# An LSTM step in a four-layer kernel: float32 state and low half formed per half, and two waits in the other order

## The chip, the cores and the metric

The kernel runs on all 8 cores of one Trainium2 chip. Each core works on its own inputs and writes its own part of the output; two cores share one of four batches. The metric is the device time in microseconds of the slowest core; lower is better.

## What is computed

The reference adds four layers to `x` (4 batches, 512 tokens, 256 features), each a conditioning followed by a mixture of experts. Cut to what matters here, the second conditioning is an LSTM over the 512 tokens of a batch, whose state at a token needs the state at the token before:

```python
def step(carry, xp_t):                       # 512 times, state of 256 values
    prev_h, prev_c = carry
    h_bar = xp_t + prev_h @ Wh               # 256 x 1024
    i, f, o = sigmoid of three quarters of h_bar; g = tanh of the fourth
    next_c = f * prev_c + i * g
    next_h = o * jnp.tanh(next_c)
    return ((next_h, next_c), next_h)

x = x + _L0_ffn_ref(_L0_cond_ref(x, ...), ...)   # 8 experts, top 2
x = x + _L1_ffn_ref(_L1_cond_ref(x, ...), ...)   # the LSTM, then 2 shared and 8 routed experts
x = x + _L2_ffn_ref(_L2_cond_ref(x, ...), ...)
x = x + _L3_ffn_ref(_L3_cond_ref(x, ...), ...)
```

## The kernel before

Every product is made of float16 pairs: a float32 value is split into a high half (its float16 rounding) and a low half (what is left), and a product is the sum of low by high, high by low and high by high. Both cores of a batch run all 512 steps of the LSTM. Each engine has its instruction order written out by hand: `step(t)` gives an engine's part of LSTM step t, and everything else (layer 0 for the tokens ahead, the splitting of expert weights into halves, the expert layers of tokens whose states are known) is cut into pieces by a plan and put between the steps, so each engine runs `step(t)`, then its pieces of the slot, then `step(t+1)`. Tokens are taken in three windows (0 to 230, 230 to 386, 386 to 512); the expert layers of one window run in the slots of the next, and those of the last window after the LSTM has ended.

The state of 256 values lies as 128 partitions by 2 columns; a column is a "half" c (0 or 1). One step goes through the engines as follows.

- TensorE (`step`, L1394 to L1409): three small matmuls L1396 put the input's part into the PSUM banks `LGA`, `LGB` and `LGO` (gates of half 0, gates of half 1, output gate). Then the low products L1383 (weights' low half by the state's high half) of state half 0 wait for `l_hi[0]`, those of state half 1 for `l_hi[1]`; the high products L1388 (weights' high half by the state's high and low halves together) wait for `l_lo`, once. `LGA` and `LGB` come first, `LGO` last. A helper makes each product, so L1383 and L1388 stand for all of them.
- VectorE (L856 to L858): three reduces L857 add the columns of each bank.
- ScalarE (L602 to L611): tanh of the gates, L606 for each half, L608 for the output gate (it writes `TOG`, semaphore `l_gate[2]`); later the tanh of the cell, L611, per half (`TC`, semaphore `l_tanh[c]`).
- VectorE (L860 to L872): L862 forms the cell `DC` per half. Then L865 waits for the output gate, L867 for the cell's tanh; L868 writes the state's high half `h16` per half c; L869 writes the float32 state into `HT` for both halves at once; L871 waits for it and subtracts to form both low halves (`l_lo`); L872 makes the next step's cell term.

L1323 is VectorE's part in splitting expert weights, L1454 the helper of all products that are not the LSTM's.

Of the kernel before, what the change touches and what calls it, by code (L numbers as in the profile page):

```python
# [9 lines left out]
ALU = mybir.AluOpType  # L10
# [10 lines left out]
C = D // P  # L21
# [238 lines left out]
def adaln_lstm_moe(nc, a, out, split):  # L260
    with ExitStack() as ctx:
        def sb(name, shape, dt=F32):
            return ctx.enter_context(nc.sbuf_tensor(name, shape, dt))

        def sem(name):
            return ctx.enter_context(nc.semaphore(name))
# [65 lines left out]
        TOG, WORK, DC, TC = (sb(n, [P, w]) for n, w in (("TOG", C), ("WORK", 2 * C), ("DC", C), ("TC", C)))  # L332
# [26 lines left out]
        p_in, p_out, hb_full, hs_tanh, n_row = (sem(n) for n in ("p_in", "p_out", "hb_full", "hs_tanh", "n_row"))  # L359
        out_row, st_out, x2_hi, x2_lo = (sem(n) for n in ("out_row", "st_out", "x2_hi", "x2_lo"))  # L360
        l_pre, l_sum, l_gate = ([sem(f"{n}{x}") for x in "abo"] for n in ("l_pre", "l_sum", "l_gate"))
        l_cell, l_tanh, l_hi = ([sem(f"{n}{x}") for x in "ab"] for n in ("l_cell", "l_tanh", "l_hi"))
        l_h, l_lo = sem("l_h"), sem("l_lo")

        V, A_, PE, G = nc.vector, nc.scalar, nc.tensor, nc.gpsimd
        block = ctx.enter_context(nc.Block())
# [7 lines left out]
        def tmp(name, n, i=0):  # L374
            return TMP[[t for t, _ in TMPW].index(name)][:, i:i + n]
# [24 lines left out]
        def d_at(part, stage, i=0):  # L400
            return D_AT[part, stage, i]
# [172 lines left out]
        def _(act):  # L574
# [60 lines left out]
            def first(part, n, slot):  # L635
                def tanh0(_):
                    act.wait_ge(g_diff, diffs(part, 1))
                    A_.activation(SM[0:n, 21:22], SM[0:n, 20:21], ACT.Tanh, scale=0.5).then_inc(g_tanh, 1)

                def xp(pos, stage="xp"):  # L640
                    m, (lo, hi) = GATE_AT[pos], tokens(part, stage)
                    act.wait_ge(d_fill, d_at(part, stage, pos) + 1)
                    A_.activation(xp_view(part, stage, pos, 0), dbank(part, stage, pos)[:, 0:hi - lo], ACT.Identity,
                                  bias=LB0[:, m:m + 1]).then_inc(d_hi, 1)

                run(part, slot, {
                    "xT": lambda _: hi(part, "xT", QH[:, 0:C * n], C * n),
                    "y0T": lambda _: hi(part, "y0T", ZH[:, 0:C * n], C * n, IS),
                    "tanh0": tanh0,
                    "h0T": lambda i: hi(part, "h0T", KH[:, i * C * n:(i + 1) * C * n], C * n, i=i),  # L650
                    "x1T": lambda _: hi(part, "x1T", XH[:, 0:C * n], C * n),
                    "xp": xp,
                    "xq": lambda pos: xp(pos, "xq"),
                })
# [121 lines left out]
        def _(dve):  # L776
            def done(sem_):
                V.drain().then_inc(sem_, 1)
# [18 lines left out]
            V.drain().then_inc(l_hi[0], 1)  # L797
            V.drain().then_inc(l_hi[1], 1)
            V.tensor_tensor(h0v[:, :, 1], HF0[:, :], h0v[:, :, 0], ALU.subtract)
            done(l_lo)  # L800
            dve.wait_ge(s_lnp, 1)
            V.tensor_scalar(LNX[:, :], LNX[:, :], SM[0:1, 0:1], SM[0:1, 2:3], ALU.subtract, ALU.mult)
            done(s_ln)
# [44 lines left out]
            def step(t):  # L848
                n = t + 1
                q = sum(t >= hi for _, hi in WINDOWS)  # L850
                width = HT_W[q]
                hv = HT[q % 2][:, 0:C * width].rearrange("p (c s) -> p c s", c=C)[:, :, t - WINDOWS[q][0]]
                h16 = H16[n % 2][:, :].rearrange("p (c v) -> p c v", v=2)

                for (bank, _, m), ready, summed in zip(GATES3, l_pre, l_sum):
                    dve.wait_ge(ready, n)  # L856
                    V.tensor_reduce(bank[:, 8:8 + m], bank[:, 0:2 * m].rearrange("p (m v) -> p m v", v=2), AX.X,  # L857
                                    ALU.add).then_inc(summed, 1)  # L858

                for c in range(C):  # L860
                    dve.wait_ge(l_gate[c], n)
                    V.scalar_tensor_tensor(WORK[:, 2 * c:2 * c + 2], TG[:, 4 * c:4 * c + 2], 1.0, TG[:, 4 * c + 2:4 * c + 4],  # L862
                                           ALU.add, ALU.mult, accum_out=DC[:, c:c + 1]).then_inc(l_cell[c], 1)

                dve.wait_ge(l_gate[2], n)  # L865
                for c in range(C):
                    dve.wait_ge(l_tanh[c], n)  # L867
                    V.scalar_tensor_tensor(h16[:, c, 0:1], TOG[:, c:c + 1], 1.0, TC[:, c:c + 1], ALU.add, ALU.mult).then_inc(l_hi[c], 1)  # L868
                V.scalar_tensor_tensor(hv, TOG[:, :], 1.0, TC[:, :], ALU.add, ALU.mult).then_inc(l_h, 1)  # L869
                dve.wait_ge(l_h, n)  # L870
                V.tensor_tensor(h16[:, :, 1], hv, h16[:, :, 0], ALU.subtract).then_inc(l_lo, 1)  # L871
                V.tensor_scalar(CS, DC[:, :], 0.5, None, ALU.mult)  # L872

            def hi_done(part, stage, i=0):
# [435 lines left out]
            for k in range(2 * NEW * UPS + 1):  # L1310
# [8 lines left out]
                if k:  # L1319
# [3 lines left out]
                    ins = V.scalar_tensor_tensor(lo_, src, gain, hi, ALU.mult, ALU.subtract)  # L1323
# [7 lines left out]
        def _(pe):  # L1331
# [11 lines left out]
            for c in range(C):  # L1343
                ins = PE.transpose(LGA[:, c:c + 1], LNX[0:1, c * P:(c + 1) * P], IDF[0:1, 0:1])
# [3 lines left out]
            for w in range(2):  # L1348
                for m in range(C):
                    for c in range(C):  # L1350
                        ins = PE.matmul(LGB[:, w * C + m:w * C + m + 1], tmp("w1_3" if w else "w1_0", P, c * D + m * P),
                                        HC[:, w * C + c:w * C + c + 1], start=c == 0, stop=c == C - 1)
            ins.then_inc(s_hc, 1)
            def factor(w3, row_, src, part=None):

                c, rr = divmod(row_, R)
                o = ((C if w3 else 0) + c) * R * R + rr * R
                at, w = (0, 512) if part is None else (part * 256, 256)
                return PE.matmul(AP_[1][0:R, at:at + w], HD[:, o:o + R], src[:, at:at + w],
                                 start=row_ == 0, stop=row_ == C * R - 1 and at + w == 512)  # L1360
# [8 lines left out]
            def step(t):  # L1369
                n = t + 1  # L1370
                h = H16[t % 2]
                if t % P == 0 or t == AHEAD:

                    pe.wait_ge(d_free, d_at(*((("tile", 1), "xq") if t == AHEAD else (("tile", t // P), "xp")), GC - 1) + 1)

                def wh(w, c, pos):
                    m = GATE_AT[pos]
                    o = OFF["Wh_ifo"] + c * 768 + m * P if m < 6 else OFF["Wh_g"] + c * 256 + (m - 6) * P
                    return w[:, o:o + P]

                def low(bank, at, m, c):
                    for k in range(m):
                        ins = PE.matmul(bank[:, 2 * k:2 * k + 1], wh(WL, c, at + k), h[:, 2 * c:2 * c + 1], start=False, stop=False)  # L1383
                    return ins

                def high(bank, at, m, c):
                    for k in range(m):
                        ins = PE.matmul(bank[:, 2 * k:2 * k + 2], wh(WH, c, at + k), h[:, 2 * c:2 * c + 2],  # L1388
                                        start=False, stop=c == C - 1 and k == m - 1)
                    return ins  # L1390

                for (bank, at, m), read in zip(GATES3, l_gate):
                    if t:
                        pe.wait_ge(read, t)  # L1394
                    o = t * 2 * GC + 2 * at
                    PE.matmul(bank[:, 0:2 * m], IDH[:, :], XP[:, o:o + 2 * m], start=True, stop=False)  # L1396

                for c in range(C):
                    pe.wait_ge(l_hi[c], n)
                    for gates in GATES3[0:2]:  # L1400
                        low(*gates, c)
                pe.wait_ge(l_lo, n)
                for gates, ready in zip(GATES3[0:2], l_pre):
                    high(*gates, 0)
                    high(*gates, 1).then_inc(ready, 1)
                for c in range(C):
                    low(*GATES3[2], c)
                high(*GATES3[2], 0)
                high(*GATES3[2], 1).then_inc(l_pre[2], 1)  # L1409
# [331 lines left out]
            for i in range(FUNITS):  # L1741
                r, _ = ring("factor", i)
                pe.wait_ge(raw_in[r], 16)
                for half in range(2):
                    ins = factor(0, 2 * i + half, RAW[r][:, half * 512:(half + 1) * 512])
# [25 lines left out]
            for q in range(NQ):  # L1771
                for i in range(4):
                    o = i * NOWN + OWN_AT[q]
                    ins = PE.matmul(AP_[0][0:OWN[q], q:q + 1], EQT[:, o:o + OWN[q]], EQB[:, i:i + 1], start=i == 0, stop=i == 3)
# [3 lines left out]
            for k in range(2 * NEW * UPS + 1):  # L1778
# [8 lines left out]
                if part < 2 and k < 2 * NEW * UPS:  # L1787
# [3 lines left out]
                    if row_:  # L1791
                        ins = factor(w3 + 1, row_, HALF[h % 2], part)
# [110 lines left out]
def build(nc, arrays):  # L1903
    a = {k: nc.dram_tensor(f"in_{k}", v.shape, mybir.dt.from_np(v.dtype), kind="ExternalInput").ap()
         for k, v in arrays.items()}
    out = nc.dram_tensor("out_0", (NOWN, D), F32, kind="ExternalOutput").ap()
    split = nc.dram_tensor("split_weights", (NEW, 2, P, 2 * HW), F16, kind="Internal").ap()
    adaln_lstm_moe(nc, a, out, split)
# [16 lines left out]
```

## Time and profile before

| | |
|---|---|
| time before, median of 3 runs | 1235.88 us (1229.38 to 1242.98) |
| the profiled execution, its own time | 1225.76 us |
| span of its slowest core | 1223.3 us (all cores: 1214.4 to 1223.3) |
| busy: TensorE matmul, weight load, VectorE, ScalarE | 87%, 74%, 70%, 47% of the span |
| LSTM steps | 512 |

The profile is that of one execution. "PE" is TensorE's matmul, "PEld" its weight load, "DVE" VectorE, "ACT" ScalarE, "SP" the DMA queue. L868 is line 868 of the kernel. Instructions of one engine overlap: one can start before the last has ended, and the view of the order of time merges neighbours of one line (x2, x3) into one row with their common time. In the chain of waits, "issue" is time in which an engine waited for nothing that the profile shows, and a "q" behind an engine (DVEq) is its sequencer.

### The profile page before, as it was taken

The numbers are of one execution on the slowest core, as the hardware profiler recorded it, in microseconds if no ns is written. First come the engines' busy times: TensorE is split into PE (matmuls) and PEld (weight loads), VectorE is DVE, ScalarE is ACT, GpSimd is POOL, SyncE is SP. The second block draws the span as 40 slices with busy tenths as digits, with TensorE's granted clock in tenths as the row PEclk, the third lists the DMA queues.
The fourth block names the chain that finished last, engine by engine and source line by source line (L and its number), as shares of the span: only waits on it lengthen the run. The fifth ranks groups of instructions, "written<-read, shape, count | busy, mean of one in ns | idle before, by whom it ended". The sixth has DMA issues, their size and how long they took to land.

```text
span 1222.8 us, 56196 instructions; the slowest of 8 cores (1214.4 to 1223.3 us)
## 1 busy us (share of the span) xinstructions
PE 1064.8 (87%) x22268; PEld 901.9 (74%) x22268; DVE 861.8 (70%) x6982; ACT 576.4 (47%) x3189; POOL 11.1 (1%) x26
## 2 busy tenths in 40 slices
PE   6598888898868888888999999998999899997875
PEld 2377777776645555558999999897899898876764
DVE  1677777777767878877777777777777677777445
ACT  2345445334455556555555554333456554333641
POOL 1000000000000000000000000000000000000000
PEclk9555555555555555555555555555555555555787
DMA  8400000000399979957132332101124332110750
GB/s 273 135 3 3 3 3 3 3 3 23 84 261 277 267 227 283 299 196 260 72 140 83 131 137 110 71 4 72 38 109 173 145 144 103 72 72 2 236 183 3
DMA packets 39732, 143.86 MB, mean 118 GB/s; under 512 B 4440, under 2 KB 5096, under 8 KB 31021
## 3 DMA queue, kind: packets, MB, share of 16 engines
q1 hardware_dynamic: 39197, 139.63, 34.3%
q8 instruction: 174, 2.85, 1.0%
q14 instruction: 89, 0.73, 0.2%
q0 software_dynamic: 272, 0.66, 0.2%
HBM read 114.84 MB, written 25.43 MB: 115 GB/s over the span
## 4 chain that ended last, share of the span: by engine, by line
PE 48%; DVE 20%; issue 12%; ACT 9%; DMA 8%; SPq 1%; DVEq 1%; POOL 0%; POOLq 0%
PE DP L1454 11%; DMA EW<-in_factors 6%; PE LGA L1383 6%; PE AP L1454 6%; PE LGA L1388 5%; PE LGB L1388 4%; PE LGB L1383 4%; DVE H L868 4%; ACT TC L611 3%; PE LGO L1388 3%; PE LGO L1383 3%; DVE EW L1323 3%; ACT TG L606 2%; DVE XP L978 2%; ACT TOG L608 2%
## 5 line engine op out<-in xcount | busy, mean ns | idle before, releaser
L606 ACT ACTIVATE TG<-LGA 128x3 f32<-128x3 f32 x512 | 88.3, 173 | 492.8 <-DVE LGA L857 492.4
L1383 PE MATMUL LGA<-H,WL 128*128 128x1 f16 x3072 | 200.7, 167 | 52.5 <-DVE H L868 48.1
L1383 PEld LDWEIGHTS LGA<-H,WL 128*128 128x128 f16 x3072 | 161.4, 105 | 70.8 <-DVE H L868 66.8
L868 DVE SCALAR_TENSOR_TENSOR H<-TOG,TC 128x1 f16<-128x1 f32 x1024 | 119.2, 159 | 120.3 <-ACT TC L611 119.1
L1383 PE MATMUL LGB<-H,WL 128*128 128x1 f16 x3072 | 194.4, 165 | 0.7 <-issue 0.7
L611 ACT ACTIVATE TC<-DC 128x1 f32<-128x1 f32 x1024 | 161.9, 199 | 16.3
L1383 PEld LDWEIGHTS LGB<-H,WL 128*128 128x128 f16 x3072 | 161.3, 104 | 0.8 <-issue 0.8
L1388 PE MATMUL LGA<-H,WH 128*128 128x2 f16 x3072 | 158.8, 167 | 0.9 <-issue 0.3
L1388 PE MATMUL LGB<-H,WH 128*128 128x2 f16 x3072 | 153.1, 165 | 2.4 <-issue 2.4
L1396 PEld LDWEIGHTS LGA<-XP,IDH 128*128 128x128 f16 x512 | 66.9, 131 | 114.0 <-ACT TG L606 84.6
L857 DVE TENSOR_REDUCE LGA<-LGA 128x3 f32<-128x6 f32 x512 | 94.1, 184 | 79.0 <-PE LGA L1388 70.9
L862 DVE SCALAR_TENSOR_TENSOR WORK<-TG 128x2 f32<-128x2 f32 x1024 | 135.4, 157 | 20.2 <-ACT TG L606 6.5
L1454 PE MATMUL AP<-QH,EW 128*128 128x115 f16 (+2 forms) x960 | 125.7, 257 | 7.6 <-issue 7.6
L1454 PE MATMUL DP<-GH,EW 128*128 128x115 f16 (+2 forms) x960 | 124.3, 255 | 3.9 <-issue 3.9
L1388 PE MATMUL LGO<-H,WH 128*128 128x2 f16 x2048 | 125.6, 165 | 1.5 <-issue 1.4
L1383 PE MATMUL LGO<-H,WL 128*128 128x1 f16 x2048 | 125.8, 165 | 0.7 <-issue 0.7
L1388 PEld LDWEIGHTS LGB<-H,WH 128*128 128x128 f16 x3072 | 121.7, 104 | 2.6 <-issue 2.6
L1396 PE MATMUL LGA<-XP,IDH 128*128 128x6 f16 x512 | 102.5, 200 | 24.0 <-ACT TG L606 19.9
L1388 PEld LDWEIGHTS LGA<-H,WH 128*128 128x128 f16 x3072 | 122.1, 105 | 1.8 <-DVE H L871 0.9
L1454 PE MATMUL DP<-GL,EW 128*128 128x115 f16 (+2 forms) x480 | 103.0, 256 | 2.0 <-issue 2.0
L1454 PE MATMUL AP<-QL,EW 128*128 128x115 f16 (+2 forms) x480 | 103.6, 256 | 0.0
L857 DVE TENSOR_REDUCE LGO<-LGO 128x2 f32<-128x4 f32 x512 | 89.7, 175 | 15.3 <-PE LGO L1388 2.7
(283 smaller groups left out, 2642.7 us busy)
## 6 DMA issues: line engine op xcount, KB each, us to landing
EW<-split_weights SPq DMA_DIRECT2D x66, 1024.0 KB, 7.4
EW<-in_stream SPq DMA_DIRECT2D x48, 512.0 KB, 5.8
split_weights<-EW SPq DMA_DIRECT2D x48, 512.0 KB, 7.7
EW<-in_factors SPq DMA_DIRECT2D x32, 256.0 KB, 6.7
EW<-in_factors SPq DMA_DIRECT2D x8, 512.0 KB, 13.9
EW<-in_resident SPq DMA_DIRECT2D x8, 512.0 KB, 13.5
EW<-in_tmpw SPq DMA_DIRECT2D x6, 256.0 KB, 8.8
EW<-in_resident SPq DMA_DIRECT2D x2, 256.0 KB, 13.4
```

The source lines that it names most:

```text
L606: A_.activation(TG[:, 4 * c:4 * c + 3], (LGA, LGB)[c][:, 8:11], ACT.Tanh, scale=1.0 / 128).then_inc(l_gate[c], 1)
L608: A_.activation(TOG[:, :], LGO[:, 8:10], ACT.Tanh, scale=1.0 / 128).then_inc(l_gate[2], 1)
L611: A_.activation(TC[:, c:c + 1], DC[:, c:c + 1], ACT.Tanh, scale=0.5).then_inc(l_tanh[c], 1)
L857: V.tensor_reduce(bank[:, 8:8 + m], bank[:, 0:2 * m].rearrange("p (m v) -> p m v", v=2), AX.X, ALU.add).then_inc(summed, 1)
L862: V.scalar_tensor_tensor(WORK[:, 2 * c:2 * c + 2], TG[:, 4 * c:4 * c + 2], 1.0, TG[:, 4 * c + 2:4 * c + 4], ALU.add, ALU.mult, accum_out=D ...
L868: V.scalar_tensor_tensor(h16[:, c, 0:1], TOG[:, c:c + 1], 1.0, TC[:, c:c + 1], ALU.add, ALU.mult).then_inc(l_hi[c], 1)
L978: V.scalar_tensor_tensor(xp_view(part, stage, pos, 1), dbank(part, stage, pos)[:, 0:to - at], LB0[:, m:m + 1], xp_view(part, stage, pos, 0 ...
L1323: ins = V.scalar_tensor_tensor(lo_, src, gain, hi, ALU.mult, ALU.subtract)
L1383: ins = PE.matmul(bank[:, 2 * k:2 * k + 1], wh(WL, c, at + k), h[:, 2 * c:2 * c + 1], start=False, stop=False)
L1388: ins = PE.matmul(bank[:, 2 * k:2 * k + 2], wh(WH, c, at + k), h[:, 2 * c:2 * c + 2], start=False, stop=c == C - 1 and k == m - 1)
L1396: PE.matmul(bank[:, 0:2 * m], IDH[:, :], XP[:, o:o + 2 * m], start=True, stop=False)
L1454: return PE.matmul(dst, l_, r_, start=start and j == 0, stop=stop and j == 3 * len(terms) - 1)
```

## The change

VectorE's float32 state (L869) and low half (L871) are written per half: one instruction for each column in place of one for both. The float32 state of half 0 stands between the high halves of half 0 and half 1. The wait for the output gate, which stood ahead of the wait for the first half's cell tanh, now stands behind it. The semaphores `l_h` and `l_lo` become pairs, and TensorE's high products of `LGA` and `LGB` wait for the low half that they use.

```diff
-        l_cell, l_tanh, l_hi = ([sem(f"{n}{x}") for x in "ab"] for n in ("l_cell", "l_tanh", "l_hi"))
-        l_h, l_lo = sem("l_h"), sem("l_lo")
+        l_cell, l_tanh, l_hi, l_h, l_lo = ([sem(f"{n}{x}") for x in "ab"] for n in ("l_cell", "l_tanh", "l_hi", "l_h", "l_lo"))
...
-            done(l_lo)
+            done(l_lo[0])
+            done(l_lo[1])
...
-                dve.wait_ge(l_gate[2], n)
                 for c in range(C):
                     dve.wait_ge(l_tanh[c], n)
+                    if c == 0:
+
+                        dve.wait_ge(l_gate[2], n)
                     V.scalar_tensor_tensor(h16[:, c, 0:1], TOG[:, c:c + 1], 1.0, TC[:, c:c + 1], ALU.add, ALU.mult).then_inc(l_hi[c], 1)
-                V.scalar_tensor_tensor(hv, TOG[:, :], 1.0, TC[:, :], ALU.add, ALU.mult).then_inc(l_h, 1)
-                dve.wait_ge(l_h, n)
-                V.tensor_tensor(h16[:, :, 1], hv, h16[:, :, 0], ALU.subtract).then_inc(l_lo, 1)
+                    V.scalar_tensor_tensor(hv[:, c:c + 1], TOG[:, c:c + 1], 1.0, TC[:, c:c + 1], ALU.add, ALU.mult).then_inc(l_h[c], 1)
+                for c in range(C):
+                    dve.wait_ge(l_h[c], n)
+                    V.tensor_tensor(h16[:, c, 1:2], hv[:, c:c + 1], h16[:, c, 0:1], ALU.subtract).then_inc(l_lo[c], 1)
                 V.tensor_scalar(CS, DC[:, :], 0.5, None, ALU.mult)
...
-                pe.wait_ge(l_lo, n)
                 for gates, ready in zip(GATES3[0:2], l_pre):
-                    high(*gates, 0)
-                    high(*gates, 1).then_inc(ready, 1)
+                    for c in range(C):
+                        pe.wait_ge(l_lo[c], n)
+                        ins = high(*gates, c)
+                    ins.then_inc(ready, 1)
```

## Rows read from the trace of the kernel before

**Rows 1.** The page's chain of waits: shares of the span by engine.

```profile
PE 48%; DVE 20%; issue 12%; ACT 9%; DMA 8%; SPq 1%; DVEq 1%; POOL 0%; POOLq 0%
```

**Rows 2.** Chain in order of time, a step at 381 us: start, us, what.

```profile
381.07 0.03 issue
381.10 0.18 DVE WORK L862 x2
381.27 0.02 issue
381.30 0.21 ACT TC L611
381.51 0.03 issue
381.54 0.02 DVEq L867
381.56 0.04 issue
381.60 0.23 DVE H L868 x2
381.83 0.08 DVE HT L869
...
382.18 0.66 DVE EW L1323
```

**Rows 3.** The same chain, a step at 1063 us.

```profile
1062.95 0.17 ACT TOG L608
1063.12 0.11 ACT TC L611
...
1063.32 0.17 DVE H L868
...
1063.54 0.24 PE LGA L1383 x3
```

**Rows 4.** The same chain, a step at 701 us.

```profile
700.83 1.09 PE AP L1454 x11
```

**Rows 5.** Instructions in order of time, VectorE at 701 us: start, us, what.

```profile
701.44 0.23 DVE L868 SCALAR_TENSOR_TENSOR H<-TOG,TC 128x1 f16<-128x1 f32 x2 [0.21 <-ACT TC L611]
```

**Rows 6.** Waits, whole span: who waited for whom, us in total, times, longest.

```profile
DVE LGA L857 <- PE LGA L1388: 71.6, 168, 3.5
PEld LGA L1383 <- DVE H L868: 66.7, 191, 0.7
```

**Rows 7.** The chain's first and last passage through the hop L867.

```profile
62.88 0.02 DVEq L867
...
1124.36 0.02 DVEq L867
```

**Rows 8.** One line's instructions, L867: count, durations in ns, first and last start.

```profile
L867 DVEq EVENT_SEMAPHORE  x512: 21/21/21, 60.3 to 1124.4; - x171
```

**Rows 9.** Instructions in order of time, VectorE and weight loads at 381 us.

```profile
381.60 0.23 DVE L868 SCALAR_TENSOR_TENSOR H<-TOG,TC 128x1 f16<-128x1 f32 x2 [0.26 <-ACT TC L611]
381.75 0.15 DVE L869 SCALAR_TENSOR_TENSOR HT<-TOG,TC 128x2 f32<-128x2 f32 x1
381.82 0.16 PEld L1383 LDWEIGHTS LGA<-H,WL 128*128 128x128 f16 x3 [0.45 <-DVE H L868]
381.90 0.16 PEld L1383 LDWEIGHTS LGB<-H,WL 128*128 128x128 f16 x3
381.94 0.17 DVE L871 TENSOR_TENSOR H<-HT,H 128x2 f16<-128x2 f32 x1
381.98 0.16 PEld L1383 LDWEIGHTS LGA<-H,WL 128*128 128x128 f16 x3
382.01 0.16 DVE L872 TENSOR_SCALAR TG<-DC 128x2 f32<-128x2 f32 x1
382.16 0.24 PEld L1388 LDWEIGHTS LGA<-H,WH 128*128 128x128 f16 x6
```

## The prediction

> **What bounds the kernel now.** I read the page's chain of waits first, to see whether one engine bounds the whole span. None does: 48% of the chain lies on TensorE, 20% on VectorE, 12% is "issue", 9% ScalarE, 8% DMA [rows 1]. The 512 steps of the LSTM run from 60.3 to 1124.4 us [rows 8], so one takes (1124.4 - 60.3) / 511 = 2.08 us on average, with other work put between. The question for this change is what ends a step, and the chain, followed through single steps, shows three kinds.
>
> In the first kind VectorE sets the pace. At 381 us the chain goes tanh of the cell, hop, the two high halves of the state (L868), the float32 state (L869), then the split work L1323, which the next step's reduce stands behind [rows 2]. In the second the recurrence itself sets it: at 1063 us the chain goes tanh of the cell, hop, L868, and from there at once to the low products L1383, which waited for it [rows 3]. In the third TensorE is full: at 701 us eleven expert matmuls take 1.09 us of the chain from 700.83 on, while both high halves of the state are done at 701.44 + 0.23 = 701.67, before these matmuls end [rows 4, 5].
>
> How many of each? The wait view gives bounds: TensorE's weight load stood idle for L868 in 191 steps, and the reduce stood idle for TensorE in 168; in the others VectorE was busy until then [rows 6]. The chain is closer: the hop L867 lies on it in 205 steps, the first at 62.88, the last at 1124.36 [rows 7]. In 88 of these the next piece after L868 is the product L1383, in 117 it is L869. In the other 307 the chain runs through TensorE's filler or DMA, and the state's path has slack.
>
> **The change, part by part.** *The two waits.* L868 stands behind two waits, the output gate's (L865) and the cell tanh's (L867). One of them can ride on the instruction; the other is an instruction of its own, and the trace names it: an EVENT_SEMAPHORE of 21 ns on L867, 512 times, one a step [rows 8]. It is the second of the two in the code, and it is the one that comes last: the chain passes 0.03 + 0.02 + 0.04 = 0.09 us between the end of the tanh and the start of L868. Where one wait rides on the instruction, the hop is 0.02 to 0.03: into L862 from ScalarE, from L862 to the cell's tanh [rows 2]. After the change the second wait in the code is the output gate's. That tanh (L608) ends before the cell's does: both are on ScalarE, L608 first, and in the recurrence's own steps the chain has 0.17 of L608 and then another 0.11 of L611 alone [rows 3], so the separate wait is passed while VectorE idles anyway. I take 0.09 - 0.02 = 0.07 us earlier for the first high half. Bounds: 0, if the separate instruction stays on the late wait, and 0.07, as no hop in the rows is under 0.02.
>
> *The split of L869 and L871.* Two more VectorE instructions a step. L868 for one column, L869 and L871 for two all take 0.15 to 0.17 us, so half the width saves nothing. But they follow each other faster than that: two L868 together take 0.23, and L869 starts 0.15 after the first [rows 9]: 0.08 a piece. Put the old start of L868 at 0. Old: high halves 0 and 0.08, L869 0.15, L871 0.34 (it waits for L869's end: 0.19 after its start), L872 0.41 [rows 9]. New: first high half -0.07, first state 0.01, second high half 0.08, second state 0.16, first low half 0.24 (its state is done at 0.01 + 0.19 = 0.20), second low half 0.16 + 0.19 = 0.35, L872 0.42. The first low half fits into the bubble in which L871 waited. VectorE's own sequence ends 0.01 later per step; what is queued behind it, L1323 and the next reduce, starts 0.01 later.
>
> *TensorE's side.* The low products of half one start 0.22 after L868's start, those of half two 0.16 later, the high products 0.18 later still [rows 9]. In the new order: half one's low at 0.22 after the new start, half two's at 0.38. The second high half starts 0.15 after the first, takes 0.16 and is seen 0.05 later: 0.36, just in time. The high products of half one are due at 0.54, of half two at 0.62. The first low half ends at 0.31 + 0.17 and is seen at 0.53; the second at 0.42 + 0.17 + 0.05 = 0.64, a stall of 0.02. The old stall is of the same size (L871 is seen at 0.34 + 0.17 + 0.05 = 0.56, the products due at 0.54), so nothing is won or lost. The four waits on l_lo in place of one cost nothing if they ride on weight loads as l_hi's second wait does: the groups of three stand 0.08 apart with and without it [rows 9]. If half two comes late after all, the price is bounded by 0.02 more in 88 steps, 1.8 us.
>
> *The sum.* 88 steps gain 0.07: -6.2 us. 117 steps lose 0.01: +1.2 us. The rest: 0, hidden by TensorE's filler (1.09 us in a step like 701's); without that filler they would be of the second kind and gain 0.07 too. Together -5.0 us. The profiled execution took 1225.76 us, so it would take 1220.8. The median of the runs shown is 10.1 above that execution, and I keep that distance: 1235.88 - 5.0 = 1230.9, about 1231 us.
>
> One rule speaks against the split. By the rows, two L868 of 0.16 each end after 0.23, so the second starts before the first is done [rows 9]. The Trainium skill, page "VectorE: DVE Perf Modes", section "The DRAIN you can't avoid", says that the next operation does not start until the pipeline has emptied, and that leaving semaphores out does not help; it adds that a next operation which isn't held starts earlier. By the strict reading the sum would be about +23 us (fourth rival); by the row it stays -5.0.
>
> **The rivals.** *More steps gain.* The chain follows one path only. If every step in which the weight load stood idle for L868 gains the whole 0.07, it is 191 x 0.07 = 13.4 us: 1222.5 us. Against it: in many of these the reduce then finds VectorE busy, as at 381 us.
> *Nothing arrives.* What a step gains, TensorE's next full step or a DMA takes back: 1236 us. For it: 307 steps have slack already; against it: the 88 have no TensorE filler on their chain, and their stall for L868 is what the chain shows.
> *The late wait stays a separate instruction*, so the change does not do what its order suggests. Then the first high half stays at 0, the second state comes at 0.23, the second low half at 0.42, and VectorE's sequence ends 0.08 later: 117 x 0.08 = +9.4 us, 1245.3 us. Against it: of the two waits it is the second in the code that has the row.
> *Slower: VectorE pays each added instruction in full.* Place: between L868 and the work behind L872, in the 117 steps. If the added state and the added low half each delay all that follows by their 0.16, the net there is 0.32 - 0.07 = 0.25 us, +29.3 us, against -6.2 from the others: +23 us, 1259 us. It decides from where the net delay exceeds 6.2 / 117 = 0.05 us a step. Against it: the spacing of 0.08.
>
> **How the numbers follow.** Forecast (-5.0, about 1231 us) 0.70; more steps gain 0.10; nothing arrives 0.11; the late wait stays 0.04; slower 0.05. A measurement of this kernel can tell about 1% (12 us) from no change. Forecast, nothing and the late wait lie inside it (-0.4%, 0, +0.8%); the first rival lies at -1.1%, the last at +1.9%. That makes faster 0.10, same 0.84 (with a little of the late wait beyond the line), slower 0.06. Range: the low end is the first rival's 1222.5 less half of the 10.1 us by which executions of the kernel before differ here, 1217; the high end is 1243, which holds "nothing arrives" and the highest run shown (1242.98); it leaves out the last two rivals.
>
> **What would show it.** Right: the separate wait's row moves to the output gate's line and its place in time to before the tanh's end; the hop to the first L868 is 0.02 to 0.04; L872 still starts about 0.42 after the old start, that is some 0.49 after the new; steps like 1063's are 0.07 us shorter, those like 381's 0.01 longer, those like 701's unchanged; TensorE's idle time for L868 falls by some 6 us or more. Wrong: the hop is still 0.09; the instructions after the first L868 stand 0.16 apart; TensorE waits for l_lo's second half in a row of its own; or the recurrence's steps shorten and the span does not.

## The result, and the profile after

| | before | after |
|---|---|---|
| median over the runs of both | 1230.37 us (1226.58 to 1243.54, 22 runs) | 1246.98 us (1234.67 to 1256.02, 22 runs) |
| ratio, 95% interval | | 1.0105 (1.008 to 1.0131) |
| the profiled execution | 1225.76 us | 1240.71 us |
| span of its slowest core | 1223.3 us | 1238.9 us (all cores: 1212.5 to 1238.9) |

The kernel got slower by about 1%, to a time above the predicted range. The ratio is of fast runs alone; two of the 22 after were in a slower state. The page's chain by engine looks as in [rows 1], with 2 points more on DMA:

```profile
PE 48%; DVE 20%; issue 11%; DMA 10%; ACT 9%; SPq 1%; DVEq 1%; POOL 0%; POOLq 0%
```

The new lines: L870 high half, L871 float32 state, L874 low half, L875 the cell term (were L868, L869, L871, L872); L869 now holds the wait for the output gate, L610 is the cell's tanh, L605 the gates' tanh, L1386 and L1391 the low and high products, L857 the reduces.

**The step itself does what was predicted.** One line's instructions, L869, on core 5; the separate wait of [rows 8] now stands on the output gate's line:

```profile
L869 DVEq EVENT_SEMAPHORE  x512: 21/21/21, 62.5 to 1138.7; - x171
```

The chain of waits on the same core at 1063 us, which answers to [rows 2, 3]. From the tanh's end (1063.38 + 0.11) to L870 there is 0.02 of issue, where it was 0.09 with the hop:

```profile
1063.38 0.11 ACT TC L610
1063.49 0.02 issue
1063.51 0.16 DVE H L870
1063.67 0.07 DVE HT L871
1063.74 0.07 DVE H L870
1063.81 0.07 DVE HT L871
1063.88 0.20 DVE H L874 x2
```

Instructions in order of time, VectorE, the same step, which answers to [rows 9]:

```profile
1063.51 0.16 DVE L870 SCALAR_TENSOR_TENSOR H<-TOG,TC 128x1 f16<-128x1 f32 x1
1063.59 0.15 DVE L871 SCALAR_TENSOR_TENSOR HT<-TOG,TC 128x1 f32<-128x1 f32 x1
1063.66 0.15 DVE L870 SCALAR_TENSOR_TENSOR H<-TOG,TC 128x1 f16<-128x1 f32 x1
1063.73 0.15 DVE L871 SCALAR_TENSOR_TENSOR HT<-TOG,TC 128x1 f32<-128x1 f32 x1
1063.80 0.28 DVE L874 TENSOR_TENSOR H<-HT,H 128x1 f16<-128x1 f32 x2
1063.99 0.16 DVE L875 TENSOR_SCALAR TG<-DC 128x2 f32<-128x2 f32 x1
```

Each of the six writes takes 0.15 to 0.16 us. The first five follow each other by 0.07 to 0.08; the last low half starts some 0.12 after the first one (1063.80 + 0.28 - 0.16 = 1063.92), as its state is done only at 1063.88. L875 starts 0.48 after the first L870, where 0.49 was predicted. The waits of the whole span on core 5, which answer to [rows 6]:

```profile
DVE LGA L857 <- PE LGA L1391: 78.2, 162, 2.2
PEld LGA L1386 <- DVE H L870: 53.2, 166, 0.5
```

The rows of [rows 6] are core 1's; on core 5 the kernel before has 67.6 us for the second, so TensorE's weight load waits 67.6 - 53.2 = 14.4 us less for the high half. So the step gained, and the time did not.

**Where the time went.** I cut the span at the start of the first high half of a step, read from the list of that line's instructions: steps 0 to 130 run before the splitting of expert weights fills the DMA (about 60 to 330 us), 130 to 230 under it (330 to 550), 230 to 511 after it. Mean of the 8 cores, us:

| | to step 0 | 0 to 130 | 130 to 230 (lowest to highest core) | 230 to 511 | behind 511 |
|---|---|---|---|---|---|
| before | 59.9 | 270.7 | 220.3 (215.4 to 224.9) | 570.0 | 98.3 |
| after | 61.2 | 266.5 | 230.1 (225.3 to 237.8) | 565.9 | 98.7 |

Outside the middle stretch the change wins 4.2 + 4.1 = 8.3 us. In it, it loses 9.8 on the mean, and the cores spread. All five parts add up to only +3.2 on the mean core; the metric is the slowest one. Core 5, the slowest after, shows the sum: 1221.3 to 1238.9 is +17.6, made of +4.7 to step 0 (where core 5 of the kernel before, at 57.9, is ahead of its others, 59.4 to 60.7), -4.1, +14.0 (222.6 to 236.6), +1.1 and +1.8 behind it.

Busy time of core 5 in 200 us in which both kernels are still splitting weights, first before, then after (columns: window, us, busy PE, PEld, DVE, ACT, POOL, granted TensorE clock, DMA share, GB/s):

```profile
330.00:530.00 200.00, 164.92 (x3243) 106.22 (x3243) 154.48 (x1170) 112.33 (x538) 0.00 (x0) 0.50 0.92 268
```

```profile
330.00:530.00 200.00, 153.75 (x3043) 98.37 (x3040) 153.42 (x1260) 105.35 (x503) 0.00 (x0) 0.50 0.98 250
```

The DMA engines are busier (0.92 to 0.98) and move less (268 to 250 GB/s); on the mean of the 8 cores it is 0.93 at 271 GB/s before and 0.96 at 258 after. VectorE's busy time in these 200 us does not grow; the clock is the same. The DMA issues of core 5 from 330 to 556 us, before and after (last column: median us to landing):

```profile
split_weights<-EW SPq DMA_DIRECT2D x47, 512.0 KB, 7.5
EW<-in_stream SPq DMA_DIRECT2D x44, 512.0 KB, 6.2
EW<-in_factors SPq DMA_DIRECT2D x29, 256.0 KB, 6.5
```

```profile
split_weights<-EW SPq DMA_DIRECT2D x46, 512.0 KB, 10.5
EW<-in_stream SPq DMA_DIRECT2D x44, 512.0 KB, 8.0
EW<-in_factors SPq DMA_DIRECT2D x29, 256.0 KB, 8.4
```

On this core the same transfers take 1.3 to 1.4 times as long, and it is not a matter of more bytes: the profile's page has 39197 packets and 139.63 MB for the data queue in both kernels. Waits of core 5 from 376 to 556 us, before:

```profile
PEld AP L1359 <- DMA EW<-in_factors: 9.9, 10, 2.2
...
ACT EW L770 <- DMA EW<-in_stream: 0.4, 1, 0.4
```

and after:

```profile
PEld AP L1362 <- DMA EW<-in_factors: 18.3, 13, 2.6
...
ACT EW L769 <- DMA EW<-in_stream: 12.4, 10, 2.9
```

TensorE waits for `in_factors` 18.3 us in place of 9.9, and ScalarE, which splits the weights with VectorE, now waits 12.4 us for `in_stream` in place of 0.4. What stands behind these waits in the engines' queues is late next, LSTM steps included. The question for the experiments: why do transfers of unchanged size slow down?

### The profile page after: what moved, and what is told of

Same layout as the page of the kernel before. It is cut to its first block, busy times and chain, and to the rows that moved or that the text cites. A ratio compares the mean times of both kernels' runs of the same rounds, so it can differ in the third digit from the quotient of the medians.

```text
span 1238.9 us, 57221 instructions; the slowest of 8 cores (1212.5 to 1238.9 us)
## 1 busy us (share of the span) xinstructions
PE 1059.2 (85%) x22268; PEld 893.9 (72%) x22268; DVE 908.6 (73%) x8006; ACT 577.8 (47%) x3189; POOL 11.1 (1%) x26
## 3 DMA queue, kind: packets, MB, share of 16 engines
q1 hardware_dynamic: 39197, 139.63, 37.1%
## 4 chain that ended last, share of the span: by engine, by line
PE 48%; DVE 20%; issue 11%; DMA 10%; ACT 9%; SPq 1%; DVEq 1%; POOL 0%; POOLq 0%
PE DP L1458 12%; DMA EW<-in_factors 7%; PE AP L1458 6%; PE LGA L1386 6%; PE LGA L1391 4%; PE LGB L1391 4%; PE LGB L1386 4%; DVE H L870 3%; ACT TC L610 3%; PE LGO L1391 3%; PE LGO L1386 3%; DVE EW L1326 2%; DVE XP L981 2%; ACT TG L605 2%; DVE H L874 2%
## 5 line engine op out<-in xcount | busy, mean ns | idle before, releaser
L605 ACT ACTIVATE TG<-LGA 128x3 f32<-128x3 f32 x512 | 88.9, 174 | 488.8 <-DVE LGA L857 488.1
L1386 PE MATMUL LGA<-H,WL 128*128 128x1 f16 x3072 | 199.9, 167 | 42.2 <-DVE H L870 34.4
L870 DVE SCALAR_TENSOR_TENSOR H<-TOG,TC 128x1 f16<-128x1 f32 x1024 | 154.7, 159 | 83.9 <-ACT TC L610 43.5
L1386 PEld LDWEIGHTS LGA<-H,WL 128*128 128x128 f16 x3072 | 161.4, 105 | 58.4 <-DVE H L870 53.2
L1386 PE MATMUL LGB<-H,WL 128*128 128x1 f16 x3072 | 194.4, 165 | 1.7 <-issue 1.7
L610 ACT ACTIVATE TC<-DC 128x1 f32<-128x1 f32 x1024 | 162.7, 200 | 17.9
L1386 PEld LDWEIGHTS LGB<-H,WL 128*128 128x128 f16 x3072 | 161.3, 104 | 3.0 <-issue 3.0
L1391 PE MATMUL LGA<-H,WH 128*128 128x2 f16 x3072 | 154.3, 165 | 5.1 <-issue 5.1
L857 DVE TENSOR_REDUCE LGA<-LGA 128x3 f32<-128x6 f32 x512 | 93.7, 183 | 85.2 <-PE LGA L1391 78.2
L1391 PE MATMUL LGB<-H,WH 128*128 128x2 f16 x3072 | 153.2, 165 | 2.0 <-issue 2.0
L871 DVE SCALAR_TENSOR_TENSOR HT<-TOG,TC 128x1 f32<-128x1 f32 x1024 | 149.9, 153 | 0.8 <-issue 0.4
L874 DVE TENSOR_TENSOR H<-HT,H 128x1 f16<-128x1 f32 x1024 | 143.7, 159 | 0.3
L1391 PE MATMUL LGO<-H,WH 128*128 128x2 f16 x2048 | 125.9, 165 | 4.2 <-issue 4.2
L1386 PE MATMUL LGO<-H,WL 128*128 128x1 f16 x2048 | 125.7, 165 | 2.6 <-issue 2.6
L1391 PEld LDWEIGHTS LGA<-H,WH 128*128 128x128 f16 x3072 | 122.9, 104 | 5.5 <-issue 5.3
L1391 PEld LDWEIGHTS LGB<-H,WH 128*128 128x128 f16 x3072 | 121.8, 104 | 2.3 <-issue 2.2
```

The costliest lines, as they stand in the source:

```text
L605: A_.activation(TG[:, 4 * c:4 * c + 3], (LGA, LGB)[c][:, 8:11], ACT.Tanh, scale=1.0 / 128).then_inc(l_gate[c], 1)
L610: A_.activation(TC[:, c:c + 1], DC[:, c:c + 1], ACT.Tanh, scale=0.5).then_inc(l_tanh[c], 1)
L871: V.scalar_tensor_tensor(hv[:, c:c + 1], TOG[:, c:c + 1], 1.0, TC[:, c:c + 1], ALU.add, ALU.mult).then_inc(l_h[c], 1)
L874: V.tensor_tensor(h16[:, c, 1:2], hv[:, c:c + 1], h16[:, c, 0:1], ALU.subtract).then_inc(l_lo[c], 1)
```

## The experiments

Every reading "130 to 230" below is the mean of 8 cores as in the table above, with the lowest and highest core. Ratios are against runs of the kernel before on the same chip.

### The two parts apart

```diff
# e1_swap: only the order of the waits
-                dve.wait_ge(l_gate[2], n)
                 for c in range(C):
                     dve.wait_ge(l_tanh[c], n)
+                    if c == 0:
+                        dve.wait_ge(l_gate[2], n)
# e2_split: all the rest of the change, the waits in their old order
```

> The kernel before with the two waits alone in the other order; float32 state and low half are still formed for both halves at once. Theory 1 (the split of the state costs what the change lost): the 205 steps that have the hop on their chain gain 0.07 us each, so some 10 to 14 us under the kernel before (ratio about 0.99). Theory 2 (a step that runs on sooner makes the cores ask for their weights at a worse moment, in the steps in which weights are split): as slow as the changed kernel or slower, ratio 1.01 or more, with the loss in steps 130 to 230 and the other steps shorter than before.

> The changed kernel with the two waits in the old order, so that only the split of state and low half is left. Theory 1: the split costs, 0.08 us in the 117 steps that VectorE bounds, so some 9 us or more over the kernel before, ratio 1.007 to 1.015. Theory 2: the recurrence is no faster than before, nothing asks sooner, so only those 9 us at most, and no added wait for the DMA in steps 130 to 230.

The swap alone: 1227.49 us, 0.9967 (0.9933 to 1.0002); 267.5 / 219.3 (213.6 to 224.4) / 566.1 for the three stretches. The split alone: 1263.05 us, 1.0248 (1.0181 to 1.0315); 272.6 / 244.4 (239.7 to 252.4) / 575.6. So the swap carries nearly all the gain outside the middle (3.2 + 3.9 = 7.1 of 8.3) and none of the loss. The split brings the loss, 24.1 in the middle stretch. Neither theory named that: the swap gained less than the first expected and was not slow as by the second, and the split lost far more than the 9 us of both.

### The new order in some of the steps only

```diff
+def halves(t):
+    return t < 0 or (t < 108 or t >= 230)   # e3_outside
+    return t < 0 or (108 <= t < 230)        # e4_inside
+    return t < 0 or (t >= 230)              # e7_late
...
+                if halves(t):   # waits and writes as after
+                else:           # as before
```

> The changed order in steps 0 to 107 and 230 to 511, the order of before in steps 108 to 229, where weights are loaded, split and stored. If the loss arises inside those steps: ratio 0.993 to 0.996, some 5 to 8 us under the kernel before, with steps 130 to 230 as long as before. If it is brought along (the cores reach that stretch earlier, or otherwise spread): ratio about 1.01 as with the whole change.

> The reverse: the changed order in steps 108 to 229 alone. If the loss arises inside those steps: ratio 1.015 to 1.02, since it has the loss and lacks the gain of the other steps. If it is brought along: ratio 0.99 to 1.00.

> The changed order in steps 230 to 511 alone, all steps ahead of them as before. The slow stretch (steps 130 to 230) lies ahead of every changed step, so nothing that the change does in time can reach it. Theory 1 (the loss is made in time: by when the cores reach that stretch): steps 130 to 230 take 215 to 225 us as before, and the later steps are some 4 us shorter, ratio 0.995 to 0.998. Theory 2 (the loss comes with the program as a whole, from its 564 more instructions, as where its code and data come to lie): steps 130 to 230 take 225 to 255 us, ratio 1.00 to 1.02.

This turned the search round. With the change only outside the middle (e3), the time is 1241.86 us, 1.006 (1.0021 to 1.01), and 130 to 230 takes 244.5 (236 to 256.5; read from an execution of 1249.97 us, the longest of this kernel): the stretch that was left as it was is slow. With the change only in the middle (e4), it is 1228.37 us, 0.9989 (0.9947 to 1.003), and 130 to 230 takes 220.1 (216 to 224.9): the stretch that was changed is not slow. With the change only from step 230 on (e7), 1245.13 us, 1.0115 (1.0073 to 1.0156), and 130 to 230, which runs before anything changed has run, takes 236.5 (232.7 to 240.9). A cause in time, from the writes or waits themselves, falls with that: the loss comes ahead of the edit. Of VectorE's instructions the traces record 8624 in e3, 8408 in e7 and 8088 in e4, against 7843 in the kernel before and 8868 in the one after.

### The DMA relieved

Both kernels below leave out half of the columns of each load of expert weights, so they compute with other weights; their instructions are the same as without the edit.

```diff
-                    load(what, i, a["stream"][SPLIT[n], :, u * RU:(u + 1) * RU], RU)
+                    load(what, i, a["stream"][SPLIT[n], :, u * RU:u * RU + RU // 2], RU // 2)
```

> The kernel before with half of each weight unit's columns loaded in the split stretch (the other half of the buffer keeps what it held, so the expert weights are wrong); the instructions are the same. If the DMA sets the pace of steps 130 to 230 in part, they take about 214 us on every core in place of 215 to 225, and the time falls by some 5 us.

> The changed kernel with the same half loads (expert weights wrong). If what the change loses is lost in waits for the DMA alone: steps 130 to 230 take about 214 us as in the kernel before with half loads, and the whole is 5 to 8 us under that one, since the steps' own gain is left. If VectorE's added work loses it: 10 us or more over that one.

With half of each stream load, the kernel before takes 1219.15 us (0.989, 0.986 to 0.992) and the one after 1212.49 (0.9839, 0.9768 to 0.991); 130 to 230 takes 210.6 and 211.6. The change is then 6.7 us faster, near the 8.3 that it wins outside the stretch. So the loss needs a full DMA. What goes is the wait and not all of the slowing: on core 5 from 330 to 530 us, in e5 and then in e6, the halved loads still land later with the change:

```profile
EW<-in_stream SPq DMA_DIRECT2D x44, 256.0 KB, 4.4
```

```profile
EW<-in_stream SPq DMA_DIRECT2D x43, 256.0 KB, 5.8
```

On the mean of the 8 cores it is 4.6 and 5.3 us, at a DMA share of 0.78 and 0.85. The DMA has room left, and the stretch is 1.0 us longer (211.6 against 210.6), less than the cores differ.

### Instructions that run after everything else

If the loss precedes the edit, the program's length is left. These kernels are the one before, with small instructions behind the engine's own end, 1024 (e10), 300 (e19) and 400 (e20) on VectorE, 1024 (e18) and 5120 (e22) on ScalarE:

```diff
# e10_tail; the others likewise, with their own count and engine
+            V.drain()
+            for k in range(2 * T):
+                if k and k % P == 0:
+                    V.drain()
+                V.tensor_scalar(QV[:, 2 * (k % P):2 * (k % P) + 2], DC[:, :], 0.5, None, ALU.mult)
```

> The kernel before with 1024 small VectorE instructions added behind its last work, as many as the change adds in its steps; they form nothing that is used. They add some 80 us at the end, to be taken off (1024 at 0.08). Theory 1 (the loss is made in time): ahead of the end all is as before, steps 130 to 230 take 215 to 225 us, and the whole is 80 us longer. Theory 2 (more instructions, wherever they stand): steps 130 to 230 take 225 to 255 us, and the whole is 90 to 115 us longer.

> The kernel before with 1024 small ScalarE instructions behind ScalarE's last work; they form nothing that is used. If the length of VectorE's program is what counts: 215 to 225 us in steps 130 to 230. If that of the whole program counts (57 thousand instructions in place of 56): 225 to 255 us. The added work itself lengthens the end, which is set aside.

> The kernel before with 300 small VectorE instructions behind its last work, 8146 in all. If there is a bound between 8112 and 8356 near 8192: 215 to 225 us in steps 130 to 230. If the loss grows with the number: about 227 us.

> The same with 400, 8247 in all. If there is a bound near 8192: 230 to 245 us in steps 130 to 230, as with 1024 added ones (242). If the loss grows with the number: about 229 us.

> The kernel before with 5120 small ScalarE instructions behind its end, so that ScalarE's program (3336 instructions in the trace before) passes 8146 too, the length from which VectorE's was slow. The time of the whole is no measure (the tail adds some 5 times the 80 us that 1024 cost); the stretch from step 130 to step 230 is: 220.3 us in the kernel before, 242 with VectorE's program above the bound. If the length counts for any engine's program, 238 to 246 us. If it counts for VectorE's alone, 218 to 223.

| | instructions recorded of VectorE, ScalarE | 130 to 230 |
|---|---|---|
| before | 7843, 3336 | 220.3 (215.4 to 224.9) |
| e19_tail300 | 8146, 3336 | 244.1 (240 to 248.4) |
| e20_tail400 | 8247, 3336 | 242.9 (235.2 to 252.9) |
| e10_tail | 8875, 3336 | 242.3 (236.5 to 245.9) |
| e18_act_tail | 7843, 4368 | 221.5 (217.8 to 225) |
| e22_act_long | 7843, 8496 | 241.8 (231.9 to 254.8) |

The times of the whole (1322.52, 1313.65, 1270.68, 1281.2 and 1736.55 us) hold the tails themselves, so they are no measure; steps 0 to 130 and 230 to 511 stay within 1.2 us of before. Instructions that start after 1220 us lengthen a stretch that ends at about 575 us by 21.5 to 23.8 us. The loss doesn't grow with their number: 300 of them cost as much as 1024. For e19 neither expectation came: it was to be fast by a bound near 8192, or at 227 if each instruction cost a little. And it is no matter of VectorE: 1024 on ScalarE do nothing, 5120, which take that engine's program past the same length, do the same harm. The windows row of core 5 from 330 to 530 us says it for e19, then for e22, in the columns above:

```profile
330.00:530.00 200.00, 152.80 (x3014) 98.19 (x3013) 143.78 (x1075) 103.80 (x491) 0.00 (x0) 0.50 0.97 241
```

```profile
330.00:530.00 200.00, 155.73 (x3063) 99.80 (x3059) 146.49 (x1101) 105.98 (x508) 0.00 (x0) 0.50 0.95 253
```

The DMA share is 0.97 and 0.95 with less moved than the 268 GB/s of the kernel before. In these 200 us `in_stream` lands, as the mean of the 8 cores' medians, after 6.2 us in the kernel before and in e18, after 8.4 in e19 and 8.1 in e22: the tails alone slow the transfers.

Is it the fetching of the longer program? The page's rows of DMA queues (packets, MB, share) have one for instructions that grows with these programs, after the change:

```profile
q14 instruction: 97, 0.79, 0.2%
```

and in e19:

```profile
q14 instruction: 92, 0.75, 0.2%
```

The kernel before has 89 packets in that row. Three packets more, 0.02 MB, can't fill 16 engines, and e18 has 97 and isn't slow. The volume of fetched instructions is not the cause.

### The place of the split weights in memory

```diff
# e15_moved (after) and e21_before_moved: contents 8 MB further on
...      # split[...] becomes split[... + 4] in the store and in the load
+    split = nc.dram_tensor("split_weights", (NEW + 4, 2, P, 2 * HW), F16, kind="Internal").ap()
# e23_shift_half (before): contents 512 KB further on
+    split = nc.dram_tensor("split_weights", (4 * NEW + 1, P // 2, 2 * HW), F16, kind="Internal").ap()
+    split = split[1:4 * NEW + 1].rearrange("(e h s) q f -> e h (s q) f", h=2, s=2)
```

> The changed kernel, 8868 VectorE instructions, with four unused sets (8 MB) ahead of the split weights in the DRAM tensor they are stored to, so that they and what is placed behind them lie elsewhere. If the longer program slows the DMA by where the tensors come to lie in memory, another place changes the stretch: 215 to 225 us again, or another value outside 225 to 240. If it is not a matter of place: 225 to 240 us as in the changed kernel, ratio about 1.01.

> The kernel before with four unused sets (8 MB) ahead of the split weights in their DRAM tensor. If the place of tensors in memory decides how fast the DMA of the stretch is, this too may change it: 225 us or more in steps 130 to 230. If 215 to 225 us: moving this tensor alone does nothing, as it did nothing for the changed kernel.

> The kernel before, with the split weights 512 KB further on in their tensor (moved by 8 MB, the contents changed nothing: 219.5). If the longer VectorE program does its harm by moving tensors in memory by something smaller than 8 MB, the stretch from step 130 to step 230 may go from 220 to 230 us or more here. If the place of this tensor doesn't matter, it stays at 218 to 223 and the time at 1225 to 1236 us.

Moved in the kernel after: 1247.67 us, 1.0166 (1.0122 to 1.0211), 130 to 230 at 241.3. Moved by 8 MB in the one before: 1232.4 us, 1.0003, at 219.5. By 512 KB: 1225.66 us, 0.9974 (0.9943 to 1.0005), at 216.9. At these shifts the place of this tensor neither makes the loss nor mends it. That other tensors, or the programs themselves, lie elsewhere when a program is longer was not tried.

### The same edit with fewer instructions

The wait for the output gate says nothing that the wait for the cell's tanh doesn't: both come from ScalarE, in that order. Without it VectorE's program is 512 shorter.

```diff
# e12_still_many: after, and in e11_fewer with halves(t) of e3_outside
-                    if c == 0:
-                        dve.wait_ge(l_gate[2], n)
# e16_joint: no gate wait, the state per half, but one low half for both columns
+                dve.wait_ge(l_h[1], n)
+                V.tensor_tensor(h16[:, :, 1], hv, h16[:, :, 0], ALU.subtract).then_inc(l_lo[0], 1)
...      # TensorE waits for l_lo[0] alone
```

> As the run with the changed order outside steps 108 to 229, but VectorE no longer waits for the output gate: ScalarE makes that tanh ahead of the cell's, so the later wait covers it. That takes 512 instructions off VectorE's program: 8112 in place of 8624; the order of the work in every step is that of the earlier run, which was 0.6% slower than the kernel before, with 236 to 257 us in steps 130 to 230. Theory 2 (a VectorE program longer than some bound between 8088 and 8408 instructions slows the DMA of that stretch): 215 to 225 us there, ratio 0.991 to 0.996. Theory 1 (made in time by the steps outside): 236 us or more there, ratio about 1.006.

> The changed kernel without VectorE's wait for the output gate: 8356 instructions in place of 8868, still above the bound if that lies between 8112 and 8356. Theory 2 with a bound: still 225 to 255 us in steps 130 to 230, ratio 1.00 to 1.02. Theory 2 without a bound (each instruction costs a little): half of the loss is left, about 225 us. If the separate wait itself did the harm: 215 to 225 us, ratio 0.993.

> The changed order with both low halves formed by one instruction again and no wait for the output gate: 7843 VectorE instructions, as many as before the change. The float32 state stays split, the hop stays short. By the change's own working the steps gain 0.07 us where the recurrence sets the pace, and nothing is lost in steps 130 to 230 (215 to 225 us): 5 to 8 us under the kernel before, ratio 0.993 to 0.996. If the split of the float32 state does the harm, not the number of instructions: ratio 1.00 or more.

| | VectorE | time, ratio | 0 to 130 | 130 to 230 | 230 to 511 |
|---|---|---|---|---|---|
| e11_fewer | 8112 | 1215.54 us, 0.988 (0.9838 to 0.9923) | 265.3 | 219.7 | 562.3 |
| e12_still_many | 8356 | 1247.07 us, 1.0145 (1.0106 to 1.0184) | 265.3 | 241.2 | 562.7 |
| e16_joint | 7844 | 1224.07 us, 0.9964 (0.9925 to 1.0003) | 268.8 | 219.6 | 567.2 |

e11 and e12 agree outside the middle; inside it 8112 instructions take 219.7 and 8356 take 241.2. The order of the work there isn't what parts them: e3, with e11's order and 8624 instructions, takes 244.5, and e4, with the new order there and 8088, takes 220.1. The windows row of e11, core 5:

```profile
330.00:530.00 200.00, 170.65 (x3381) 110.98 (x3379) 161.82 (x1213) 114.40 (x555) 0.00 (x0) 0.50 0.89 274
```

The DMA is back at 0.89, with 274 GB/s. So the change pays once VectorE's program is short enough: e11 beats both kernels, by 1.2% the one before. e16 keeps the program short, but the joint low half gives back most of the gain.

## Why the prediction was wrong

- *The hop and the swap of the waits*: right. 0.09 became 0.02 and the separate wait moved to the gate's line. Alone it is worth 7.1 us outside the middle stretch; the working had 6.2, from 88 steps of the whole chain.
- *The split of the writes at 0.07 to 0.08 apiece*: right as VectorE's time. The Trainium skill's page "VectorE: DVE Perf Modes", section "The DRAIN you can't avoid", says that the next operation does not start until the pipeline has emptied; read strictly, that would have put them 0.15 apart. The rows after show 0.07, so here the measurement decides against that reading; its exception, that a next operation which isn't held starts earlier, agrees with the rows. Where the hop stays, the split costs what the rival "the late wait stays" said: e2 loses 1.9 + 5.6 = 7.5 us outside the middle, against that rival's 9.4 for the whole.
- *TensorE neither wins nor loses*: right; a wait for the low half (L874) has no row among the waits after.
- *The sum, -5.0*: right in sign, short in size, for the steps outside the middle: -8.3, and -6.7 for the whole where the DMA is relieved. For the whole as it is, the medians give +16.6 in its place. (The forecast of 1231 was added to 1235.88, the median of three runs; that of 22 is 1230.37, so the miss is larger than the distance from 1231 says.)
- *"The rest: 0, hidden by TensorE's filler"*: this step failed. More than half of the 100 steps of the middle stretch belong to that rest (the chain of the kernel before has its hop in 46 of them). They run under a DMA that is 0.93 busy, and there the transfers came 1.3 to 1.4 times as late on core 5, which cost 9.8 us on the mean core and 14.0 on that one, the slowest. The working costed the two added instructions a step only by their time on VectorE. It had no term for the program's length, 7843 to 8868 instructions, and it is the length that did it. So the prediction's own last sign of being wrong came: the recurrence's steps shorten and the span does not.
- *The rivals*: none was this one. "Nothing arrives" let a DMA take back what a step gains, but no more than that, and the range ended at 1243, as the two rivals with a loss were left out. Both priced it on VectorE alone. In e19 VectorE's part of each step is that of the kernel before, and the stretch is as slow. That 1246.98 lies near the 1245.3 of "the late wait stays" is chance: its sign, a hop of 0.09, is not in the trace.

What is shown: the loss follows the length of VectorE's or ScalarE's program, over a bound between 8112 and 8146 recorded instructions on VectorE and between 4368 and 8496 on ScalarE; it falls on a stretch with a full DMA, wherever the added instructions stand; it goes when the program is shortened or the DMA relieved. With full loads, the eight kernels below both bounds take 216.9 to 221.5 us from 130 to 230 and the ten above one of them 230.1 to 244.5, each read from one execution. TensorE's program has over 44,000 recorded instructions in all of them, so they say nothing of its length. What stays open: by what way a longer program slows the transfers. The amount fetched and, at the shifts tried, the place of the split weights are excluded; where the programs and the other tensors lie was not tried. Open too is why the profiled execution of after lost less in the middle (230.1) than the other long programs (236.5 to 244.5); its 1240.71 us lie 6.3 under the median of its runs, so it is a mild one. e15, with the same steps, has 241.3 there at 1248.81 us.

## What to carry to other kernels

Before adding instructions to every step of an unrolled loop, count the engine's program: here 8146 recorded VectorE instructions in place of 8112 or fewer cost some 24 us in a DMA-bound stretch that the added ones don't run in. That the same number holds for another kernel is not shown. Where an edit's loss lies in a stretch it doesn't touch, put the same number of idle instructions behind the engine's end: that separates length from time in one run. Of two waits ahead of one instruction, write the late one first (worth 7.1 us here outside the middle stretch), and drop the one that the other implies (e12 is 4.4 us shorter there than the kernel after).

## What the hardware showed that was not expected

A program's length alone changed the speed of transfers: with 300 instructions behind the end (e19), the mean of the 8 cores from 330 to 530 us goes from 271 to 241 GB/s at a DMA share of 0.93 and 0.95, and the weights' store lands after 10.5 us in place of 7.9. The effect is a step and not a slope: 8112 instructions, 219.7 us; 8146, 244.1; 8875, 242.3. And it isn't tied to one engine, as ScalarE's program at 8496 gives 241.8.
